# Two attention layers on eight cores: the low part of the first layer's probabilities on VectorE out of PSUM instead of GpSimd out of SBUF, maxima written straight into the stacks, the values' low part summed on TensorE

### What does this kernel compute?

```python
x = L0_attn_x                                   # (4, 256, 512) float32
xn = _layernorm(x)
s = attention(xn, wq, wk, wv, wo)               # rotary, causal, 32 heads of 16
g = _silu(one_of_8_experts(xn))                 # argmax of a router
x = x + s * g
xn = _layernorm(x)
s = grouped_attention(xn, w_qkv, b_qkv, w_dense, b_dense)   # 8 key heads, causal
g = _silu(two_of_4_low_rank_experts(xn))
x = x + s * g

# in both attentions
scores = jnp.einsum('bqhd,bkhd->bhqk', q, k) * scale
probs = jax.nn.softmax(jnp.where(mask, scores, NEG_INF), axis=-1)
ctx = jnp.einsum('bhqk,bkhd->bqhd', probs, v)
```

### Which lines change?

In the first layer ScalarE's second exponential writes the float32 probabilities back over the scores in PSUM, and VectorE subtracts p_hi from them there, 128x1536 in one operation, behind the first weight split of the next turn; the low parts alternate between two places. GpSimd has no subtraction left in this layer. In the second layer GpSimd keeps the first seven turns out of SBUF; the last one is VectorE's whole, out of PSUM. The maxima are written as float16 by the reduction itself, and their low row stays zero. A third matmul for each block adds high probabilities by low values on TensorE into the same 16 columns, so that VectorE divides straight out of PSUM. TensorE's next scores wait for VectorE's subtraction where they waited for ScalarE's exponential.

```diff
...
             at = 0 if x.layer == 0 else 2 * (x.group % 2)
             return psBW[:, at:at + score_banks(x.layer), :]
+        def in_psum(x):
+
+            return x.layer == 0 or x.group == GROUPS - 1
+
         def exact_place(x):
-            at, w = (0, 3 * 512) if x.layer == 0 else (2 * 512 * (x.group % 2), 2 * 512)
-            return p32[:, at:at + w]
+            if in_psum(x):
+                return scores_place(x).rearrange("p a n -> p (a n)")
+            return p32[:, 2 * 512 * (x.group % 2):2 * 512 * (x.group % 2 + 1)]
+
+        def low_done(x):
+
+            return (s["p_lo"], min(x.n, GROUPS) + 1) if in_psum(x) else (s["p_low"], x.group + 1)
         def high_place(x):
...
         def low_place(x):
-            if x.layer == 0 or x.group % 2 == 0:
+            if x.group % 2 == 0:
                 return p_lo[:, 0:512 * score_banks(x.layer)]
+            if x.layer == 0:
+                return p32[:].bitcast(F16)[:, 0:512 * score_banks(x.layer)]
             return kT[0][:].rearrange("p j r n -> p (j r n)")
-        SHARED = (GROUPS - 2, GROUPS - 1, TILES * GROUPS - 1)
-
-        def low_share(x):
-
-            w = 512 * score_banks(x.layer)
-            return w if x.n not in SHARED else w // 2
-
         def last_in_place(x):
-            return x.n if x.layer == 0 else max(GROUPS, x.n - 1)
+            return max(GROUPS, x.n - 1)
         def chunked(x):
...
                     pool.tensor_tensor(dst[..., low:low + HD], src, dst[..., 0:HD], ALU.subtract).then_inc(s[f"qk_lo{l}"], 1)
             def low_parts(x):
-                w = low_share(x)
                 pool.wait_ge(s["p32"], x.n + 1)
-                if x.n:
-                    pool.wait_ge(s["pv"], last_in_place(x))
-                pool.tensor_tensor(low_place(x)[:, 0:w], exact_place(x)[:, 0:w], high_place(x)[:, 0:w],
-                                   ALU.subtract).then_inc(s["p_lo"], 1)
+                pool.wait_ge(s["pv"], last_in_place(x))
+                pool.tensor_tensor(low_place(x), exact_place(x), high_place(x), ALU.subtract).then_inc(s["p_low"], 1)
             def run0(these, jobs):
                 turn, count, jobs, ahead = in_flight(these, jobs)
                 for k in range(count):
-                    if turn(k - 1) is not None:
-                        low_parts(turn(k - 1))
                     for x in sum(jobs[k], []) if k < len(jobs) else []:
                         job(*x)
                     if k == 2:
                         clear_keys()
             def run1(these):
-                for x in these:
+                for x in these[:-1]:
                     low_parts(x)
             rms(0, 0, TILES, 1)
...
                         act.wait_ge(s["pv"], last_in_high_place(x))
                     act.activation(high_place(x), src, ACT.Exp, scale=scale).then_inc(s["p_hi"], 1)
                 else:
-                    if n:
-
-                        act.wait_ge(s["p_lo"], last_in_place(x))
-                    if last_in_place(x) > SHARED[0]:
-
-                        act.wait_ge(s["p_lo_rest"], sum(m < last_in_place(x) for m in SHARED))
+                    if not in_psum(x) and x.group < 2:
+
+                        act.wait_ge(s["pv"], GROUPS)
+                    elif not in_psum(x):
+                        act.wait_ge(s["p_low"], x.group - 1)
                     act.activation(exact_place(x), src, ACT.Exp, scale=scale).then_inc(s["p32"], 1)
             def chunk_hi(x):
...
                 dve.tensor_copy(dst[0:BLK, :, 0, :], src[0:BLK])
                 dve.tensor_copy(dst[BLK:P, :, 1, :], src[BLK:P]).then_inc(s["k_t"], 1)
-            def maxima_place(x):
-
-                return neg_max[:] if x.layer == 0 else neg_max[:, x.group % 2:x.group % 2 + 1]
-
             def maxima(x):
-                at = maxima_before(x.n)
+                at, first, q = maxima_before(x.n), GROUP * x.group, qs[x.layer]
                 for j in range(score_banks(x.layer)):
                     dve.wait_ge(s["s_ps"], at + j + 1)
                     if x.layer == 0 and j == 0:
-                        out, src = maxima_place(x)[:, 0, :], psS[:, at % 2, :].rearrange("p (h k) -> p h k", h=GROUP)
+                        out, src = q[:, 0, first:first + GROUP, MAXROW], psS[:, at % 2, :].rearrange("p (h k) -> p h k", h=GROUP)
                     else:
                         pair = j - (x.layer == 0)
-                        out = maxima_place(x)[:, QT[x.layer] - 1, PAIRS * pair:PAIRS * (pair + 1)]
+                        out = q[:, QT[x.layer] - 1, first + PAIRS * pair:first + PAIRS * (pair + 1), MAXROW]
                         src = psS[:, (at + j) % 2, :].rearrange("p (h k) -> p h k", h=PAIRS)
                     dve.tensor_reduce(out, src, AX.X, ALU.max, negate=True).then_inc(s["s_max"], 1)
-
-            def max_rows(x):
-                q, top_of = qs[x.layer], maxima_place(x)
-                at = slice(GROUP * x.group, GROUP * (x.group + 1))
-
-                dve.wait_ge(s["s_max"], maxima_before(x.n + 1))
-                dve.tensor_copy(q[:, :, at, MAXROW], top_of).then_inc(s["max_hi"], 1)
-                dve.wait_ge(s["max_hi"], x.n + 1)
-                dve.tensor_tensor(q[:, :, at, MAXROW + 1], top_of, q[:, :, at, MAXROW], ALU.subtract).then_inc(s["max_lo"], 1)
             def outputs(x):
                 l, g, n = x
...
                     dve.wait_ge(s[f"attn{(n - 1) // GROUPS}"], (n - 1) % GROUPS + 1)
                 dve.wait_ge(s["pv"], n + 1)
-                dve.tensor_copy(o_sum[:, 0:w], o_ps[:, 0:w, :, HD + 1:VW]).then_inc(s["o_lo"], 1)
                 dve.reciprocal(recip[:, 0:w], o_ps[:, 0:w, :, HD]).then_inc(s["recip"], 1)
-                dve.wait_ge(s["o_lo"], n + 1)
-                dve.tensor_tensor(o_sum[:, 0:w], o_ps[:, 0:w, :, 0:HD], o_sum[:, 0:w], ALU.add).then_inc(s["o_sum"], 1)
-                dve.wait_ge(s["o_sum"], n + 1)
                 dve.wait_ge(s["recip"], n + 1)
                 if g % 2 == 0 and g:
                     dve.wait_ge(s[f"at_ps{l}"], g // 2)
                 at = GROUP * HD * (g % 2)
                 dst = attn[l][:, :, at:at + GROUP * HD].rearrange("p t (h d) -> p t h d", d=HD)
-                dve.tensor_tensor(dst, o_sum[:, 0:w], recip[:, 0:w].unsqueeze(3).broadcast_to([P, w, GROUP, HD]),
+                dve.tensor_tensor(dst, o_ps[:, 0:w, :, 0:HD], recip[:, 0:w].unsqueeze(3).broadcast_to([P, w, GROUP, HD]),
                                   ALU.mult).then_inc(s[f"attn{l}"], 1)
-            def low_rest(x):
-                lo, hi = low_share(x), 512 * score_banks(x.layer)
+            def low_parts(x):
                 dve.wait_ge(s["p32"], x.n + 1)
-                dve.wait_ge(s["pv"], last_in_place(x))
-                dve.tensor_tensor(low_place(x)[:, lo:hi], exact_place(x)[:, lo:hi], high_place(x)[:, lo:hi],
-                                  ALU.subtract).then_inc(s["p_lo_rest"], 1)
+                if x.n > 1:
+                    dve.wait_ge(s["pv"], x.n - 1)
+                dve.tensor_tensor(low_place(x), exact_place(x), high_place(x), ALU.subtract).then_inc(s["p_lo"], 1)
             def chunk_lo(x):
                 l, c = x.layer, x.group // 2
...
                         maxima(turn(k))
                         if turn(k + 1) is not None:
                             k_turned(turn(k + 1))
-                        max_rows(turn(k))
                     for x in mine[0]:
                         job(*x)
-                    if k == GROUPS - 1:
-                        low_rest(turn(k - 1))
                     if k < GROUPS:
                         split(split_by[2 * k + 1])
+                    if turn(k - 1) is not None:
+                        low_parts(turn(k - 1))
                     if turn(k - 2) is not None:
                         outputs(turn(k - 2))
-                    if k == GROUPS:
-                        low_rest(turn(k - 1))
                     if chunked(turn(k - 3)):
                         chunk_lo(turn(k - 3))
                     for x in mine[1]:
...
             def run1(these):
                 maxima(these[0])
-                max_rows(these[0])
                 for k in range(GROUPS + 1):
                     if k + 1 < GROUPS:
                         maxima(these[k + 1])
-                        max_rows(these[k + 1])
                     if 1 < k < GROUPS:
                         outputs(these[k - 2])
                     if k > 2 and chunked(these[k - 3]):
                         chunk_lo(these[k - 3])
                     if k == GROUPS:
-                        low_rest(these[GROUPS - 1])
+                        low_parts(these[GROUPS - 1])
                         outputs(these[GROUPS - 2])
                     if k < GROUPS:
                         for x in beside1.get(k, []):
...
                 l, k, n = x
                 pe.wait_ge(s["qm_t"], n + 1)
-                if n:
-                    pe.wait_ge(s["p32"], last_in_place(x))
+                if 0 < n < GROUPS + 2:
```

(28 more changed lines are left out.)

### Where does the old version spend its time?

The page is one execution under the profiler, slowest core; times in us unless marked ns, Lnnn a source line. Parts: engine busy times, 40 slices in busy tenths (PEclk is TensorE's granted clock), DMA queues, the critical chain, the costliest instruction groups (busy, mean ns, idle before and its releaser), DMA issues.

```text
span 195.1 us, 3131 instructions; the slowest of 8 cores (193.8 to 195.1 us)
## 1 busy us (share of the span) xinstructions
PE 150.7 (77%) x1174; PEld 82.6 (42%) x1174; DVE 159.8 (82%) x312; ACT 103.4 (53%) x141; POOL 55.3 (28%) x51
## 2 busy tenths in 40 slices
PE   4789898899599599595987849569896758476771
PEld 1245344444255346354454516233575334344330
DVE  2778977878858959899598995999968989967962
ACT  3268797908338353562546754710568665546610
POOL 6400351002403606050060423401122057444700
PEclk9999999999789969999699997999999996957576
DMA  5999799387034180643506470000000000000001
GB/s 160 218 298 319 222 144 251 115 231 199 3 108 108 31 168 19 92 127 108 108 0 129 108 131 13 3 0 0 3 0 0 0 3 2 2 3 0 0 0 54
DMA packets 5054, 16.97 MB, mean 87 GB/s; under 512 B 560, under 2 KB 816, under 8 KB 5040
## 3 DMA queue, kind: packets, MB, share of 16 engines
q1 hardware_dynamic: 5040, 16.78, 34.4%
HBM read 16.52 MB, written 0.26 MB: 86 GB/s over the span
## 4 chain that ended last, share of the span: by engine, by line
PE 43%; DVE 33%; issue 8%; DMA 6%; ACT 6%; SPq 1%; POOL 1%; DVEq 0%
PE psS L1047 12%; PE psBW L1047 11%; DMA slots<-in_w_qkv 6%; DVE qs L915 5%; DVE neg_max L908 4%; DVE w_qkv L665 3%; DVE attn L939 3%; PE psT L1061 3%; PE psS L1114 2%; PE psO L1171 2%; PE psBW L1132 1%; PE psS L1112 1%; DVE w_o L665 1%; PE psBW L1144 1%; PE psBW L1140 1%
## 5 line engine op out<-in xcount | busy, mean ns | idle before, releaser
L449 POOL TENSOR_TENSOR p_lo<-p,p_hi 128x1536 f16<-128x1536 f32 (+2 forms) x11 | 30.3, 2752 | 83.0 <-PE psO L1173 54.2
L908 DVE TENSOR_REDUCE neg_max<-psS 128x2 f32<-128x512 f32 (+1 forms) x40 | 26.0, 683 | 7.1 <-PE psS L1114 7.1
L665 DVE SCALAR_TENSOR_TENSOR w_qkv<-slots,w_qkv 128x1024 f16<-128x1024 f32 x15 | 27.7, 1846 | 1.4 <-ACT w_qkv L482 1.4
L586 ACT ACTIVATE p_hi<-psBW 128x1536 f16<-128x1536 f32 (+1 forms) x14 | 17.7, 1267 | 19.2 <-PE psBW L1144 19.0
L1047 PE MATMUL psBW<-w_qkv,xT 128*128 128x512 f16 x84 | 22.3, 414 | 0.8 <-DVE w_qkv L665 0.8
L594 ACT ACTIVATE p<-psBW 128x1536 f32<-128x1536 f32 (+1 forms) x16 | 19.8, 1235 | 0.7 <-POOL p_lo L449 0.7
L575 ACT ACTIVATE qmT<-psT 128x512 f16<-128x512 f16 (+1 forms) x16 | 7.8, 490 | 23.1 <-PE psT L1061 23.1
L482 ACT ACTIVATE w_qkv<-slots 128x1024 f16<-128x1024 f32 x15 | 15.8, 1053 | 7.9 <-DMA slots<-in_w_qkv 7.9
L1047 PE MATMUL psBW<-w_exp,xT 128*128 128x512 f16 x72 | 18.5, 398 | 0.0
L1061 PE MATMUL psT<-ident,qs 128*128 128x128 f16 x80 | 9.2, 233 | 9.2 <-DVE qs L917 5.9
L665 DVE SCALAR_TENSOR_TENSOR w_exp<-slots,w_exp 128x1024 f16<-128x1024 f32 x10 | 14.7, 1476 | 1.4 <-ACT w_exp L482 1.4
(11 more groups left out here) (190 smaller groups left out, 315.4 us busy)
## 6 DMA issues: line engine op xcount, KB each, us to landing
slots<-in_w_exp SPq DMA_DIRECT2D x16, 512.0 KB, 5.5
slots<-in_w_qkv SPq DMA_DIRECT2D x6, 512.0 KB, 9.4
slots<-in_w_o SPq DMA_DIRECT2D x4, 512.0 KB, 5.6
slots<-in_w_q SPq DMA_DIRECT2D x2, 512.0 KB, 5.0
x<-in_x SPq DMA_DIRECT2D x1, 512.0 KB, 4.7
slots<-in_w_kv SPq DMA_DIRECT2D x1, 512.0 KB, 3.7
slots<-in_bias SPq DMA_DIRECT2D x1, 256.0 KB, 6.4
slots<-in_w_b SPq DMA_DIRECT2D x1, 256.0 KB, 2.8
```

What stands on the lines that cost most here:

```text
L449: pool.tensor_tensor(low_place(x)[:, 0:w], exact_place(x)[:, 0:w], high_place(x)[:, 0:w], ALU.subtract).then_inc(s["p_lo"], 1)
L586: act.activation(high_place(x), src, ACT.Exp, scale=scale).then_inc(s["p_hi"], 1)
L665: dve.scalar_tensor_tensor(out=dst[:, 1], in0=src, scalar=WS, in1=dst[:, 0], op0=ALU.mult, op1=ALU.subtract).then_inc(s["w_lo"], 1)
L908: dve.tensor_reduce(out, src, AX.X, ALU.max, negate=True).then_inc(s["s_max"], 1)
```

### How long did it take before?

| | |
|---|---|
| time, median of 3 runs | 199.8 us (199.68 to 200.08) |
| profiled execution, span of the slowest core | 195.1 us (cores 193.8 to 195.1), granted TensorE clock 0.912 |
| TensorE busy | 150.7 us (77%) |
| VectorE busy | 159.8 us (82%) |
| ScalarE busy | 103.4 us (53%) |
| GpSimd busy | 55.3 us (28%), of it 30.3 us in 11 subtractions for p_lo |
| chain that ended last | TensorE 43%, VectorE 33%, issue 8% |
| first layer, VectorE, one turn: cast and subtraction of the maxima | 0.19 and 0.20 us |
| first layer, VectorE, one turn: copy and addition of the outputs' low part | 0.28 and 0.29 us |
| first layer, TensorE: 24 matmuls of probabilities by values | 0.6 us (from 84.24 to 84.82 us) |
| second layer: from one copy of the turned queries on ScalarE to the next | 3.87 us (from 171.67 to 175.54 us) |

### What happened to the run time?

Faster: a run takes 9.4% less time than it did.

The kernel takes 181.0 us in the median of 5 runs (180.5 to 182.4) against 200.05 us before; the ratio is 0.906 with an interval of 0.902 to 0.910. In this document a time is the median of all executions of a kernel and a ratio is that of its fast executions alone, without those in which the cores of one die show a lower granted clock or that lie over 1.5% above the fastest; by these alone the kernel with only the low part moved took 190.4 us, and the one with the maxima back 189.0 us.

The account below looks back on a forecast made before the run. VectorE and TensorE were taken to share the end of first-layer turns, TensorE at its lower clock to bound the second layer's. 8 + 2 + 2.5 + 0.5 = 13 us off 199.8 us, rounded to 187.0 us, range 182.0 to 192.0 us.

Parts of the forecast that it names:

- the split and the price of the low part: First layer, VectorE: weight split beside GpSimd takes 3.79 us, alone 1.22 us; low part of 128x1536 added at 1.75 us.
- VectorE's accumulation out of psS: First-layer turns: it should end some 1.6 us earlier, and nearly all of TensorE's 2.04 us wait goes.
- 1.3 us for each of six turns, 8 us in all: First layer: TensorE's wait nearly gone, twelve more short matmuls give about 0.3 us back; 1.3 us a turn, about 8 us.
- 2 us less in the drain of the first layer: Drain of the first layer: two stretched operations shrink and half subtractions become whole ones, about 2 us less.
- 3 us in the second layer and at the end: Second layer: stretched cast of the maxima gone, multiply not stretched, only 2.5 us; at the end no more than 0.5 us.
- TensorE at its lower clock bounds these turns at 3.87 us: Second-layer turns: TensorE, with eight more matmuls each, holds them at nearly the old 3.87 us, so only 2.5 us counted.
- The multiply with one source in PSUM: Second layer: multiply of the outputs, reading PSUM and one SBUF tile, expected not to be stretched to 1.64 us.
- The way to the other side: First layer: split long without GpSimd, VectorE keeps 3.79 us plus 1.75 less 0.96 us a turn; about 207 us; slower: 0.03.

### Why was the prediction right in kind and too small?

**The main cause.** VectorE no longer stands still while GpSimd subtracts out of SBUF in the first layer. With nothing changed in the kernel before but GpSimd's subtraction of that layer cut to 64 of 1536 columns, the kernel took 177.9 us against 200.05 us: this alone is worth 22 us. The whole subtraction on VectorE takes about 13 us of it back (191.9 us with the low part alone moved, 0.948 of the time before against 0.885), and the maxima and the values' low part bring about another 10 us, half of it in the second layer (181.0 us). With a GpSimd subtraction that nobody waits for put back into the kernel after, started ahead of the weight split of each turn, it took 203.6 us against 181.0 us; the same subtraction started about 1 us later, behind the split, cost only 3.4 us (184.4 us). The split took 3.63 us in the first of these kernels and 1.21 us in the second. So the order of the start decides. This agrees with the Trainium skill, SBUF — State Buffer, § Who interferes with whom: a VectorE instruction with two SBUF inputs and a GpSimd one that reads SBUF exclude each other, and the one that issues first keeps the other blocked.

**The account of six first-layer turns**, the second to the seventh. 69.8 us before; 51.7 us with GpSimd's work cut (-18.1); about 60 us once VectorE does the whole low part (+8.5); 55.6 us with maxima and values changed too (-4.6). In the turns that ran at a clock of 1.00, each of the two smaller parts is worth 0.4 us, which is what it takes off VectorE (0.38 us, and 0.57 us less some of 12 matmuls more).

**Right: the split and the price of the low part.** The forecast was that the 3.79 us split falls to 1.22 us and that 1536 columns out of PSUM take 1.75 us. They took 1.22 and 1.75 us, and TensorE's wait of 2.04 us for psS went. VectorE's accumulation out of psS came 1.3 us sooner behind the start of the split, where 1.6 us were forecast.

**The step that failed: 1.3 us for each of six turns, 8 us in all.** They gave 14.2 us. For the three turns that had run at a clock of 1.00 it was about right: 10.87 to 9.39 us, 11.15 to 9.44 us and 10.18 to 9.71 us, 3.7 us together. But every second turn had a mean granted clock of 0.86 before and took 12.5 us, and these three gave 10.6 us. Two of them fell from 12.5 to 9.1 us: TensorE's wait of 2 us stood at the end of each of four turns, and behind every second one the matmuls ran slow (five in 2.13 us instead of 1.08 us). With the waits the low clock went. The chain of waits of the kernel before had shown both durations, and only the wait was counted. The third, with a cast of the maxima stretched to 2.39 us, which was not counted in this layer either, fell from 12.58 to 8.84 us. So the whole of the gain that was missed lies in the turns at the low clock.

**Wrong: 2 us less in the drain of the first layer.** It took 1.8 us more. The stretched operations did shrink there (a split of 2.67 us to 1.22 us, a multiply of 1.09 us to 0.29 us), but the low part out of PSUM keeps the score banks until VectorE has been through them: TensorE stood 2.61 us for VectorE's subtraction before the second scores of the last turn, where before the change it had needed only ScalarE's exponential. With GpSimd's work merely cut, the stretch fell from 35.9 to 32.3 us; with the low part alone moved to VectorE it was 37.6 us. How much of that difference is this one wait was not measured.

**Too small: 3 us in the second layer and at the end.** It was 5.4 us. The step that failed was that TensorE at its lower clock bounds these turns at 3.87 us. Before, TensorE was granted 0.78 from 155 to 179 us, and in three turns of that stretch it waited for a cast of 1.9 to 2.1 us. After, without the casts, it was granted 1.00 from 141 to 165 us and the turns took 2.2 to 3.1 us. The two small parts of the change did this, and not the low part: moved alone it left the second layer at 44.3 us. With the maxima's part added to it the layer took 38.8 us, with the values' part added 40.9 us. The multiply with one source in PSUM was indeed no longer stretched (0.22 us beside GpSimd's 2.13 us).

**The way to the other side** supposed that the split was long for another reason than GpSimd, and gave 207 us. The cut of GpSimd's work excludes it.

**Open.** The timed difference between the kernel after and the one with the maxima back (8 us) is larger than the stages behind the first turn's start explain: in the median of the cores 3.7 us in the turns, 2.3 us in the second layer and 0.3 us in the first turn. Why the cores differ by over 6 us after the change, where they agreed within 1.3 us before, is explained in part: after, their first turns began between 32.7 and 37.1 us. Before, they began between 32.9 and 35.6 us, and the three cores that began last had a second turn of 10.9 us instead of 12.6 us, which drew them together again. Why they begin at different times was not tried.

### What carries over to other kernels?

Before pricing work that is moved off GpSimd, look for VectorE operations with SBUF sources that take two or three times their usual time in the same stretch, and count that time as GpSimd's; the free time that GpSimd seems to offer can be VectorE's. If GpSimd must work there, let it start just behind VectorE's SBUF operation or place it beside operations that read PSUM. When a wait of TensorE goes, price the matmuls behind it at the full clock too, and when a result stays in PSUM for VectorE, look for who waits for that bank.

### What did the runs show of the hardware?

A shift of GpSimd's start from 0.36 us behind to 0.56 us ahead of VectorE's split, with the same work, moved the kernel from 184.4 to 203.6 us. The loser stands, it isn't slowed in proportion: the split took 3.63 us beside 3.10 us of GpSimd, GpSimd 3.82 us beside a split of 1.21 us. Five splits of 128x1024 that started while GpSimd's subtraction had 0.60, 0.92, 1.67, 2.54 and 2.72 us left took 1.68, 2.01, 2.75, 3.63 and 3.79 us, so each took what was left and 1.1 us more; alone it takes 1.22 us.

In no trace was a VectorE operation with one source in PSUM stretched beside GpSimd: the subtraction of 128x1536 kept 1.75 us, the reductions 0.69 us, the multiply 0.22 us. One-source operations on SBUF can be: the cast of four columns took 2.12 us beside GpSimd. The Trainium skill, SBUF — State Buffer, § Who interferes with whom, names casts among the operations that can take the pair of ports shared with GpSimd, and says that reductions never contend on trn2. The rows agree, though the reductions here read PSUM.

A low clock went with waits of TensorE as short as 2 us: behind the first and the third of four such waits five matmuls took 2.13 us instead of 1.08 us, at the lower of the clock's two levels (1.2 and 2.4 GHz), and the turn was granted 0.86 in the mean; the same turns without the wait were granted 1.00.
